# Zero rows under two attentions, and four result buffers in the rule turns of a one-core language tower

## The chip, the cores and the metric

The kernel runs on one core of one Trainium2 chip. The metric is the device time of one execution in microseconds (us), from the profiler's own runs of the whole program; lower is better. All tensors are 32-bit floating point unless a row says otherwise.

## The reference, cut to what matters

A tower of five parts over 16 sequences of 256 tokens with 64 channels (4096 tokens).

```python
h = einsum('bsd,bsde->bse', base[ids], rules[rule_of[ids]])      # 100 rules, each 64 x 64
h = h + attention0(layernorm(h))    # layernorm, qkv, softmax(q k' + rel_bias) * scale, v, proj, layernorm
h = h + lstm_part(layernorm(h))     # 256 recurrent steps
h = h + attention1(layernorm(h))    # scores = softmax((x W) x' / 8), out = scores x
h = h + experts(layernorm(h))       # 64 experts, best two for each token, 64 -> 128 -> 64
```

Channels are 64, so a product over channels has 64 rows of the 128 x 128 array, or 65 where a row of ones carries a bias.

## The kernel before, in words

The program is written engine by engine: in each stage every engine has its own list of instructions, and semaphores tie them together. The stages follow one another with a meeting of all engines between them.

**Front.** The token ids are gathered and a rule is looked up for each (`tokens`). VectorE (DVE) builds masks, clears constants (the memsets of L571 to L582), lays out positions (`route_dve`, whose last instruction is L694), prepares small weights (L304 to L330) and then copies half of the picked rule matrices (L593); ScalarE (ACT) copies the other half (L461). GpSimd (POOL) first gathers 32 tiles of embeddings (L392), then scatters them by rule into `rows_in` (L399), for which it waits for the positions.

**Rule turns.** 22 turns of 512 rows. The queue of SyncE (SP) loads a turn into one of four `xb` (L434) and stores a turn's result from `y64` (L439). `y64` has two buffers, the lower 64 partitions of the two `hT`; the traces name it `hT`. The order on SP is written out: load of turn t, then store of turn t - 4. TensorE (PE) transposes turn t (L732), and multiplies turn t - 2 (L517) before it. ACT copies the transposed rows out (L741). DVE copies the product from PSUM to `y64` (L601); from turn 2 on it waits until the store of turn t - 2 has landed. PE multiplies turn u only when turn u - 2 has been copied (`kept`). The multiplication here has 128 rows already: `picked` holds zeros in its upper 64 rows and `xT` ones.

**First attention** (`attention_in`). One step for each of the 16 sequences, the engines working on neighbouring sequences at once. PE's order in step n: transposes of sequence n (L857), transposes of the output of n - 5 (L865), mixing of n - 2 (L872), query product (L878) and value product (L880) of n, transposes of the probabilities of n - 1 (L888), scores of n (L894). DVE's order: bias and row maximum of the scores of n - 1 (L975), roots (L955 to L957), normalising, mixing, adding back, measuring (L943, L946, L950). L878, L880 and L894 have 65 rows; all the others of PE have 128.

**Second attention** (`attention_out`). Four turns of four sequences each, phase after phase for the four: transposes (L1075, 128 rows), query products (L1078, 64 rows), scores (L1082, 64 rows), transposes of probabilities (L1090, 128 rows), mixing (L1097, 128 rows).

After it come the router, the routing and the expert turns, which the change doesn't touch.

Of the kernel before, what the change touches and what calls it, by code (L numbers as in the profile page):

```python
# [14 lines left out]
P = 128  # L15
ALU = mybir.AluOpType
# [8 lines left out]
DEPTH = 4  # L25
TURN = 4
# [3 lines left out]
SLOTS = 4  # L30
# [91 lines left out]
class Memory:  # L122


    def __init__(self, nc, ctx, s):
        self.nc, self.ctx = nc, ctx

        def sb(name, shape, dt=F32):
            return ctx.enter_context(nc.sbuf_tensor(name, shape, dt))

        NT, C, T, B = s.NT, s.C, s.T, s.B
# [67 lines left out]
        self.hT = [sb(f"hT{k}", [P, TURN, P]) for k in range(2)]  # L199
        self.y64 = [t[0:C, :, :].rearrange("p k (f c) -> p (k f) c", f=2) for t in self.hT]  # L200
        self.yb = [sb(f"yb{k}", [P, TURN, C]) for k in range(2)]
# [14 lines left out]
        self.qkvT = [sb(f"qkvT{k}", [C, C + 1]) for k in range(3)]  # L216
        self.mqk = [sb("mqk0", [C + 1, C + 1]), sb("mqk1", [C, C])]
        self.wvp = sb("wvp", [C + 1, C])
        self.hankel = sb("hankel", [P, 3 * P])
# [5 lines left out]
        self.an = [sb(f"an{k}", [P, 2, C]) for k in range(SLOTS)]  # L225
        self.aT = [sb(f"aT{k}", [C + 1, 2 * P]) for k in range(SLOTS)]
        self.qT = [sb(f"qT{k}", [C + 1, 2 * P]) for k in range(SLOTS)]
        self.v = [sb(f"v{k}", [P, 2, C]) for k in range(SLOTS)]
# [69 lines left out]
def prepare_weights_dve(nc, m, s, dve, pe_done, cp):  # L298

    C, bank = s.C, m.bank  # L300
    link = Link(dve, m)
# [8 lines left out]
    for k in range(3):  # L310
        ins_ = nc.vector.tensor_copy(m.qkvT[k][:], bank[4][0:C, k * 65:(k + 1) * 65])
# [15 lines left out]
    dve.wait_ge(pe_done, 10)  # L327
    link(nc.vector.tensor_scalar(m.mqk[0][:], bank[5][0:C + 1, 0:C + 1], -1.0, None, ALU.mult))
    link(nc.vector.tensor_scalar(m.wvp[:], bank[6][0:C + 1, 0:C], m.scale[0:C + 1, 0:1], None, ALU.mult))
    link(nc.vector.tensor_tensor(m.wvp[C:C + 1, :], m.wvp[C:C + 1, :], m.pbias[C:C + 1, :], ALU.add))  # L330


def tokens(nc, m, s, ins):

    NT, C, R = s.NT, s.C, s.RULES
    HI, LO = s.VOCAB // TABLE_ROW, TABLE_ROW
    turns = s.rule_turns
# [8 lines left out]
    x_in = [m.sem(f"rule_x{k}") for k in range(DEPTH)]  # L346
    y_out = [m.sem(f"rule_y{k}") for k in range(2)]
    turned, copied, multiplied, kept = (m.sem(f"rule_{x}") for x in ("turned", "copied", "multiplied", "kept"))
# [22 lines left out]
    with nc.Block() as block:  # L371
# [30 lines left out]
        def _(sp):  # L402
            sp.dma_start(m.ids[:], ins["x"].rearrange("b (h p) -> (b h) p", p=P)).then_inc(ids_in, 16)
            loads = [(m.qkv[0:s.C, :], ins["L0_attn_qkv_w"]), (m.qkv[s.C:s.C + 1, :], row(ins["L0_attn_qkv_b"])),
                     (m.wp[:], ins["L0_attn_proj_w"]), (m.mqk[1][:], ins["L1_attn_W"]),
                     (m.g1[:], col(ins["L0_attn_ln1_g"])), (m.b1[:], col(ins["L0_attn_ln1_b"])),
# [22 lines left out]
            sp.wait_ge(scattered, 16 * NT)  # L429
            for t in range(turns + DEPTH):  # L430
                if t < turns:
                    if t >= DEPTH:
                        sp.wait_ge(turned, t - DEPTH + 1)
                    sp.dma_start(m.xb[t % DEPTH][:], turn_rows(rows_in, t)).then_inc(x_in[t % DEPTH], 16)  # L434
                if t >= DEPTH:
                    u = t - DEPTH
                    sp.wait_ge(kept, u + 1)
                    rows = rows_out[u * s.TURN_ROWS:(u + 1) * s.TURN_ROWS, :]
                    sp.dma_start(rows.rearrange("(k p) c -> p k c", p=s.RULE_ROWS), m.y64[u % 2][:]).then_inc(y_out[u % 2], 16)  # L439
            for j in range(2):  # L440
                sp.wait_ge(y_out[j], 16 * (turns // 2))

# [84 lines left out]
        def _(dve):  # L527
            link = Link(dve, m)
# [31 lines left out]
            for g in range(NT // GROUP):  # L560
                t = tiles_of(g)
# [4 lines left out]
            for g in range(NT // GROUP):  # L566
                t = tiles_of(g)
# [3 lines left out]
            nc.vector.memset(m.ones_nt[:], 1.0).then_inc(filled, 1)  # L571
            nc.vector.memset(m.eps[:], EPS).then_inc(filled, 1)
            for k in range(SLOTS):
                nc.vector.memset(m.aT[k][C:C + 1, :], 1.0).then_inc(filled, 1)
            for k in range(2):
                nc.vector.memset(m.xT[k][C:P, :, :], 1.0).then_inc(filled, 1)
# [13 lines left out]
            with dve.Fori(0, turns) as i:  # L590
                owners = load_owners(nc, mybir.EngineType.DVE, m, i * (2 * HALF_TURN) + HALF_TURN, HALF_TURN, R)
                for k, e in enumerate(owners):
                    ins_ = nc.vector.tensor_copy(m.picked[0:C, bass.ds(i * (2 * HALF_TURN) + HALF_TURN + k, 1), :].rearrange("d a c -> d (a c)"),  # L593
                                                 m.rules[:, bass.ds(e, 1), :].rearrange("d a c -> d (a c)"))
                ins_.then_inc(picked_v, 1)
            for t in range(turns):
                j = t % 2
                dve.wait_ge(multiplied, t + 1)
                if t >= 2:
                    dve.wait_ge(y_out[j], 16 * (t // 2))  # L600
                nc.vector.tensor_copy(m.y64[j][:], m.bank[2 + j][0:C, :].rearrange("p (k c) -> p k c", k=2 * TURN)).then_inc(kept, 1)  # L601

# [192 lines left out]
def attention_in(nc, m, s, ins):  # L795

    C, B, L = s.C, s.B, s.L
    K = C + 1
# [11 lines left out]
    near = lambda b: m.bank[b % 4]  # L810
# [9 lines left out]
    with nc.Block() as block:  # L820
# [27 lines left out]
        def _(pe):  # L848
            for w in range(2 * WARMERS):
                nc.tensor.matmul(m.bank[7][:], m.ones_b[:], m.mask[:, 0:512], start=True, stop=True)  # L850
            for n in range(B + 6):
# [23 lines left out]
                if exists(n):  # L875
                    aT = m.aT[n % SLOTS]
                    pe.wait_ge(a_copied, n + 1)
                    nc.tensor.matmul(near(n)[0:K, q_at], m.mqk[0][:], aT[0:K, :], start=True, stop=True)  # L878
                    for j in range(HALVES):
                        ins_ = nc.tensor.matmul(near(n)[:, v_at][:, j * C:(j + 1) * C], aT[:, j * P:(j + 1) * P], m.wvp[:],  # L880
                                                start=True, stop=True)
                    ins_.then_inc(projected, 1)
# [8 lines left out]
                if exists(n):  # L891
                    pe.wait_ge(q_copied, n + 1)
                    for j in range(HALVES):
                        ins_ = nc.tensor.matmul(wide(n)[:, j * L:(j + 1) * L], m.qT[n % SLOTS][0:K, j * P:(j + 1) * P],  # L894
                                                m.aT[n % SLOTS][0:K, :], start=True, stop=True)
                    ins_.then_inc(scored, 1)
# [134 lines left out]
def attention_out(nc, m, s, ins):  # L1031
# [16 lines left out]
    with nc.Block() as block:  # L1048
# [17 lines left out]
        def _(pe):  # L1066
# [3 lines left out]
            with pe.Fori(0, turns) as i:  # L1070
# [5 lines left out]
                for k in slots:  # L1076
                    wait_apart(pe, eA, i * (2 * SLOTS) + (2 * k + 2))
                    nc.tensor.matmul(narrow[k][0:C, q_at], mqk[:], m.aT[k][0:C, :], start=True, stop=True).then_inc(mQ, 1)  # L1078
                for k in slots:
                    wait_apart(pe, eQ, n(i, k))  # L1080
                    for j in range(2):
                        ins_ = nc.tensor.matmul(wide[k][:, j * 2 * P:(j + 1) * 2 * P], m.qT[k][0:C, j * P:(j + 1) * P],  # L1082
                                                m.aT[k][0:C, :], start=True, stop=True)
                    ins_.then_inc(mS, 1)
# [17 lines left out]
        def _(dve):  # L1102
            dve.sem_inc(eO, SLOTS)
            with dve.Fori(0, turns) as i:
                for k in slots:
                    dve.wait_ge(mQ, n(i, k))
                    nc.vector.tensor_copy(m.qT[k][0:C, :], narrow[k][0:C, q_at]).then_inc(eQ, 1)
                for k in slots:
# [665 lines left out]
```

## Time and profile before

| what | us |
|---|---|
| median of 3 runs | 995.62 |
| lowest and highest | 993.84, 998.09 |
| the profiled execution's own time | 992.59 |
| its span, first to last instruction | 990.9 |
| front, up to the first scatter | 0 to 49.2 |
| scatter and picks | 49.2 to 93.0 |
| rule turns | 93.0 to 140.0 |
| first attention | 140.0 to 266.1 |
| LSTM | 266.1 to 650.7 |
| its output and norm | 650.7 to 667.2 |
| second attention | 667.2 to 732.3 |
| router and routing | 732.3 to 831.0 |
| expert turns | 831.0 to 940.7 |
| combining | 940.7 to 990.9 |

How to read it: all times within the kernel are microseconds from the first instruction of the profiled execution. The stages follow each other, so that microseconds saved in one stage move all later ones. The clock that a view lists (PEclk) is the granted share of TensorE's 2.4 GHz: 1.00 is 2.4 GHz, 0.50 is 1.2 GHz, and a value between is a mean over a stretch with both.

### The profile page before, as it was taken

To read this page: it belongs to the slowest core of one execution; us is meant where nothing else is said; L and a number is where in the kernel's file an instruction comes from. 1 tells how busy PE (TensorE), PEld (TensorE's weight loads), DVE (VectorE), ACT (ScalarE), POOL (GpSimd) and SP (SyncE) were. 2 spreads that over 40 slices of the span, in tenths; PEclk is the share of its full clock that TensorE was granted. 3 is DMA by queue.
4 is the path that set the end of the run, shared out by engine and by line. 5 is a ranking of instruction groups with operands and counts; after the bars stand their busy time and mean duration, and the time that the engine had idled before them with its cause. 6 is when DMAs were issued, how large, how long until landed. Compare 5 with 4: busy or idle time off the path is not lost. (4 is left out here: it accounts for less than half of the span.)

```text
span 990.9 us, 18700 instructions
## 1 busy us (share of the span) xinstructions
PE 738.9 (75%) x5758; PEld 526.0 (53%) x5763; DVE 582.3 (59%) x2325; ACT 392.4 (40%) x1914; POOL 247.9 (25%) x275
## 2 busy tenths in 40 slices
PE   4602849999488888888888888839968588999800
PEld 3201737788355555555555555526758146999800
DVE  9853326988555555555555555575668653778721
ACT  5061423555355555555555555544532011333200
POOL 7774028400100000000000000000120177707475
PEclk9955975655599999999999999968965556999955
DMA  8921631400020000000000000005000002656512
GB/s 164 89 33 47 142 71 23 97 5 0 38 113 1 2 2 1 2 1 1 2 2 1 2 2 1 2 1 86 0 0 1 5 26 73 152 131 150 124 33 52
DMA packets 103156, 41.47 MB, mean 42 GB/s; under 512 B 92488, under 2 KB 98859, under 8 KB 102443
## 3 DMA queue, kind: packets, MB, share of 16 engines
q1 hardware_dynamic: 70010, 23.74, 10.7%
q0 software_dynamic: 7168, 7.35, 5.4%
q10 hardware_dynamic: 25906, 9.47, 3.6%
q8 instruction: 38, 0.62, 0.3%
q14 instruction: 34, 0.28, 0.1%
HBM read 20.35 MB, written 20.19 MB: 41 GB/s over the span
## 5 line engine op out<-in xcount | busy, mean ns | idle before, releaser
L1227 PE MATMUL bank<-mask,ones_b 128*64 128x512 bf16 x832 | 228.6, 390 | 0.0
L1215 PEld LDWEIGHTS bank<-ring,wh 128*64 128x64 f32 x2048 | 140.1, 138 | 160.6 <-DVE ring L1307 160.6
L1215 PE MATMUL bank<-ring,wh 128*64 128x16 f32 x2048 | 164.9, 213 | 47.8 <-DVE ring L1307 47.8
L1062 POOL TENSOR_TENSOR an<-xc,rstd 128x128 f32 x16 | 6.3, 400 | 439.8 <-POOLq L1057 398.0
L1301 DVE TENSOR_TENSOR terms<-forget,bank 64x16 f32<-64x16 f32 x256 | 44.4, 173 | 100.5 <-ACT forget L1242 95.9
L1242 ACT ACTIVATE forget<-bank 64x16 f32<-64x16 f32 x256 | 45.5, 178 | 134.7 <-PE bank L1215 134.7
L741 ACT COPY xT<-bank 64x256 f32<-64x256 f32 x144 | 53.0, 368 | 114.1 <-PE bank L732 49.0
L1307 DVE TENSOR_TENSOR ring<-emit,tanc 64x16 f32<-64x16 f32 x256 | 42.7, 167 | 63.3 <-ACT tanc L1251 63.3
L1227 PEld LDWEIGHTS bank<-mask,ones_b 128*64 128x64 bf16 x832 | 71.0, 109 | 16.4 <-issue 6.6
L1565 POOL DMA_INDIRECT rows_in<-xc,pos_i x64 | 62.6, 978 | 68.1 <-POOLq L1520 48.9
L1304 DVE TENSOR_TENSOR_SCAN bank<-factors,terms 64x32 f32<-64x32 f32 x256 | 59.6, 233 | 15.1 <-ACT terms L1246 0.3
L732 PE MATMUL bank<-ident,xb 128*128 128x128 f32 x144 | 30.4, 296 | 49.6 <-DMA xb<-rows_in 49.6
L1251 ACT ACTIVATE tanc<-bank 64x16 f32<-64x16 f32 x256 | 46.4, 181 | 46.9 <-DVE bank L1304 46.6
L1603 PE MATMUL bank<-xT,w 65*128 65x128 f32 x392 | 55.0, 283 | 0.6 <-ACT xT L741 0.2
L1200 PE MATMUL bank<-span,wi 65*64 65x128 f32 x264 | 54.6, 292 | 0.9 <-PEq L820 0.9
L1603 PEld LDWEIGHTS bank<-xT,w 65*128 65x128 f32 x392 | 47.6, 191 | 5.1 <-issue 3.3
L1629 PE MATMUL bank<-late,hT 128*128 x384 | 48.2, 268 | 0.0
L1629 PEld LDWEIGHTS bank<-late,hT 128*128 128x128 f32 x384 | 46.7, 192 | 0.0
L1246 ACT ACTIVATE terms<-bank 64x16 f32<-64x16 f32 x256 | 45.8, 179 | 0.1
L1244 ACT ACTIVATE factors<-bank 64x16 f32<-64x16 f32 x256 | 45.8, 179 | 0.0
L732 PEld LDWEIGHTS bank<-ident,xb 128*128 128x128 f32 x144 | 17.8, 164 | 52.3 <-issue 50.7
L1248 ACT ACTIVATE emit<-bank 64x16 f32<-64x16 f32 x256 | 45.5, 178 | 0.1
(266 smaller groups left out, 1441.4 us busy)
## 6 DMA issues: line engine op xcount, KB each, us to landing
xb<-rows_in SPq DMA_DIRECT2D x74, 128.0 KB, 2.6
rows_out<-yb ACTq DMA_DIRECT2D x48, 128.0 KB
rows_in<-place SPq DMA_DIRECT2D x2, 1792.0 KB, 8.0
rows_in<-xc ACTq DMA_DIRECT2D x3, 1024.0 KB, 6.3
rows_out<-hT SPq DMA_DIRECT2D x22, 128.0 KB, 2.7
late<-in_L_ffn_W SPq DMA_DIRECT2D x1, 2048.0 KB
span<-in_L_tok_rule_transform SPq DMA_DIRECT2D x1, 1600.0 KB, 24.1
rows_in<-xc,pos_i POOLq DMA_INDIRECT x64, 2.1
```

The source lines that it names most:

```text
L732: ins = nc.tensor.transpose(m.bank[j][:, a * P:(a + 1) * P], rows[:, 2 * a:2 * a + 2, :].rearrange("p k c -> p (k c)"), m.ident[:])
L741: nc.scalar.copy(m.xT[j][0:s.C, odd:TURN:2, :], src).then_inc(copied, 1)
L1200: nc.tensor.matmul(gate_bank(q, k)[0:C, 0:AHEAD * B], m.wi[:, q * C:(q + 1) * C], m.xseq[:, first], start=True, stop=False, skip_group_che ...
L1215: nc.tensor.matmul(gate_sums(q, k), m.wh[:, q * C:(q + 1) * C], m.ring[:, (k - 1) % RING, :], start=False, stop=True, skip_group_check=Tru ...
L1227: nc.tensor.matmul(m.bank[2 * (w % 3)][C:P, :], m.ones_b[:, 0:C], m.mask[:, 0:512], start=True, stop=True, skip_group_check=True)
L1244: nc.scalar.activation(m.factors[:, :, 1], gate_sums(1, k), ACT.Sigmoid).then_inc(entered, 1)
L1246: nc.scalar.activation(m.terms[:, :, 0], gate_sums(2, k), ACT.Tanh).then_inc(entered, 1)
L1251: nc.scalar.activation(m.tanc[:], m.cells[:, :, 1], ACT.Tanh).then_inc(tanned, 1)
L1304: nc.vector.tensor_tensor_scan(m.cells[:].rearrange("c b t -> c (b t)"), m.factors[:].rearrange("c b t -> c (b t)"), m.terms[:].rearrange( ...
L1565: pool.indirect_dma_start(rows_in, index, m.xc[:, t, :], None).then_inc(scattered[which], 16)
L1603: ins_ = nc.tensor.matmul(m.bank[2 + k2][:, k * P:(k + 1) * P], m.w1[k2][:, k, :], m.xT[k2][0:C + 1, k, :], start=True, stop=True)
L1629: ins_ = nc.tensor.matmul(m.bank[4 + k2][:, k * C:(k + 1) * C], m.hT[k2][:, k, :], m.w2_all[:, bass.ds(owners[k], 1), :].rearrange("h a c ...
```

## The change

The operands of the 64- and 65-row products of both attentions become 128 rows high. `mqk`, `wvp`, `aT` and `qT` get 128 partitions, the rows above the data are cleared once in the front with memsets on DVE (four small ones and eight of 64 x 256), and the products read all 128 rows. The results are the same sums with zeros added. The query product of the second attention gets a 65th output column, which is zero, so that the copy of `qT` clears the row of ones from its operand.

In the rule turns `y64` gets four buffers (the upper 64 partitions of the two `hT` as well), the store of turn u is placed after the load of turn u + 6 in SP's order, where it stood after that of turn u + 4, and DVE's copy waits for the store of four turns ago.

```diff
-        self.y64 = [t[0:C, :, :].rearrange("p k (f c) -> p (k f) c", f=2) for t in self.hT]
+        self.y64 = [t[half * C:(half + 1) * C, :, :].rearrange("p k (f c) -> p (k f) c", f=2) for half in range(2) for t in self.hT]
...
-        self.mqk = [sb("mqk0", [C + 1, C + 1]), sb("mqk1", [C, C])]
-        self.wvp = sb("wvp", [C + 1, C])
+        self.mqk = [sb(f"mqk{k}", [P, C + 1]) for k in range(2)]
+        self.wvp = sb("wvp", [P, C])
...
-        self.aT = [sb(f"aT{k}", [C + 1, 2 * P]) for k in range(SLOTS)]
-        self.qT = [sb(f"qT{k}", [C + 1, 2 * P]) for k in range(SLOTS)]
+        self.aT = [sb(f"aT{k}", [P, 2 * P]) for k in range(SLOTS)]
+        self.qT = [sb(f"qT{k}", [P, 2 * P]) for k in range(SLOTS)]
...
-    y_out = [m.sem(f"rule_y{k}") for k in range(2)]
+    KEPT, LAG = 4, 6
+    y_out = [m.sem(f"rule_y{k}") for k in range(KEPT)]
...
-            for t in range(turns + DEPTH):
+            for t in range(turns + LAG):
                 if t < turns:
                     if t >= DEPTH:
                         sp.wait_ge(turned, t - DEPTH + 1)
                     sp.dma_start(m.xb[t % DEPTH][:], turn_rows(rows_in, t)).then_inc(x_in[t % DEPTH], 16)
-                if t >= DEPTH:
-                    u = t - DEPTH
+                if t >= LAG:
+                    u = t - LAG
                     sp.wait_ge(kept, u + 1)
                     rows = rows_out[u * s.TURN_ROWS:(u + 1) * s.TURN_ROWS, :]
-                    sp.dma_start(rows.rearrange("(k p) c -> p k c", p=s.RULE_ROWS), m.y64[u % 2][:]).then_inc(y_out[u % 2], 16)
+                    sp.dma_start(rows.rearrange("(k p) c -> p k c", p=s.RULE_ROWS), m.y64[u % KEPT]).then_inc(y_out[u % KEPT], 16)
...
+            for pad in (m.wvp[C:P, :], m.mqk[0][C:P, :], m.mqk[1][C:P, :], m.mqk[1][0:C, C:C + 1]):
+                link(nc.vector.memset(pad, 0.0))
             for k in range(SLOTS):
+                link(nc.vector.memset(m.aT[k][C:P, :], 0.0))
                 nc.vector.memset(m.aT[k][C:C + 1, :], 1.0).then_inc(filled, 1)
+                link(nc.vector.memset(m.qT[k][C:P, :], 0.0))
...
-                if t >= 2:
-                    dve.wait_ge(y_out[j], 16 * (t // 2))
-                nc.vector.tensor_copy(m.y64[j][:], m.bank[2 + j][0:C, :].rearrange("p (k c) -> p k c", k=2 * TURN)).then_inc(kept, 1)
+                if t >= KEPT:
+                    dve.wait_ge(y_out[t % KEPT], 16 * (t // KEPT))
+                nc.vector.tensor_copy(m.y64[t % KEPT], m.bank[2 + j][0:C, :].rearrange("p (k c) -> p k c", k=2 * TURN)).then_inc(kept, 1)
...
-                    nc.tensor.matmul(near(n)[0:K, q_at], m.mqk[0][:], aT[0:K, :], start=True, stop=True)
+                    nc.tensor.matmul(near(n)[0:K, q_at], m.mqk[0][:], aT[:], start=True, stop=True)
...
-                        ins_ = nc.tensor.matmul(wide(n)[:, j * L:(j + 1) * L], m.qT[n % SLOTS][0:K, j * P:(j + 1) * P],
-                                                m.aT[n % SLOTS][0:K, :], start=True, stop=True)
+                        ins_ = nc.tensor.matmul(wide(n)[:, j * L:(j + 1) * L], m.qT[n % SLOTS][:, j * P:(j + 1) * P],
+                                                m.aT[n % SLOTS][:], start=True, stop=True)
...
-                    nc.tensor.matmul(narrow[k][0:C, q_at], mqk[:], m.aT[k][0:C, :], start=True, stop=True).then_inc(mQ, 1)
+                    nc.tensor.matmul(narrow[k][0:C + 1, q_at], mqk[:], m.aT[k][:], start=True, stop=True).then_inc(mQ, 1)
...
-                        ins_ = nc.tensor.matmul(wide[k][:, j * 2 * P:(j + 1) * 2 * P], m.qT[k][0:C, j * P:(j + 1) * P],
-                                                m.aT[k][0:C, :], start=True, stop=True)
+                        ins_ = nc.tensor.matmul(wide[k][:, j * 2 * P:(j + 1) * 2 * P], m.qT[k][:, j * P:(j + 1) * P],
+                                                m.aT[k][:], start=True, stop=True)
...
-                    nc.vector.tensor_copy(m.qT[k][0:C, :], narrow[k][0:C, q_at]).then_inc(eQ, 1)
+                    nc.vector.tensor_copy(m.qT[k][0:C + 1, :], narrow[k][0:C + 1, q_at]).then_inc(eQ, 1)
```

## Rows read from the trace of the kernel before

**Rows 1.** The page's 40 slices of the span: granted clock, tenths

```profile
PEclk9955975655599999999999999968965556999955
```

**Rows 2.** Tile hT (y64) up to 330 us: what DVE waited for, and landings

```profile
  DMA rows_out<-hT: 23.0, 17
...
DMA to landing us min/median/max: 2.6/2.7/4.0
```

**Rows 3.** Timeline of the rule turns: start us, us, engine line, [idle before <-releaser]

```profile
98.33 0.44 PE L732 MATMUL bank<-ident,xb 128*128 128x128 f32 x2
...
99.78 0.44 PE L732 MATMUL bank<-ident,xb 128*128 128x128 f32 x2
...
130.90 0.44 PE L732 MATMUL bank<-ident,xb 128*128 128x128 f32 x2
...
134.15 1.12 PE L517 MATMUL bank<-late,xT 128*64 128x64 f32 x16 [1.74 <-DVE hT L601]
136.71 0.68 DVE L601 COPY hT<-bank 64x512 f32<-64x512 f32 x1 [2.10 <-DMA rows_out<-hT]
```

**Rows 4.** The same timeline, SP's queue: one store issue

```profile
118.15 0.61 SPq L439 DMA_DIRECT2D rows_out<-hT  x1
```

**Rows 5.** The page's DMA issues: the loads, KB each, median us to landing

```profile
xb<-rows_in SPq DMA_DIRECT2D x74, 128.0 KB, 2.6
```

**Rows 6.** Timelines of the front, DVE and POOL, and PE's first rule turn

```profile
26.38 0.27 DVE L581 MEMSET wh<- 64x256 f32 x1
...
45.04 0.18 DVE L694 CAST pos_i<-pos_f 128x32 int32<-128x32 f32 x1
...
49.21 1.01 POOL L399 DMA_INDIRECT rows_in<-h,pos_i  x1 [0.30 <-issue]
...
88.31 1.05 DVE L593 COPY late<-span  x4 [0.74 <-issue]
...
93.00 0.29 PEld L732 LDWEIGHTS bank<-ident,xb 128*128 128x128 f32 x2 [44.80 <-issue]
```

**Rows 7.** Windows of the first attention: length, busy of PE, PEld, DVE, ACT, POOL, clock, DMA

```profile
186.30:193.00 6.70, 4.97 (x37) 4.10 (x36) 6.25 (x35) 3.92 (x15) 0.58 (x2) 1.00 0.66 144
193.10:244.20 51.10, 50.74 (x200) 43.26 (x199) 43.25 (x235) 25.43 (x87) 0.00 (x0) 0.50 0.12 24
```

**Rows 8.** Timeline of the first attention: three starts of DVE's step, a wait of PE

```profile
191.56 0.14 PEld L865 LDWEIGHTS bank<-ident,xc 128*64 128x64 f32 x2 [1.98 <-DVE xc L968]
...
192.16 0.42 DVE L975 CUSTOM_DVE_ANT_0 place<-bank,relbias 128x256 f32<-128x256 f32 x1
...
203.81 0.42 DVE L975 CUSTOM_DVE_ANT_0 place<-bank,relbias 128x256 f32<-128x256 f32 x1
...
243.49 0.42 DVE L975 CUSTOM_DVE_ANT_0 place<-bank,relbias 128x256 f32<-128x256 f32 x1 [0.78 <-PE bank L894]
```

**Rows 9.** Windows of the second attention, columns as in rows 7

```profile
688.10:694.60 6.50, 6.50 (x16) 4.58 (x14) 2.73 (x7) 2.64 (x11) 0.00 (x0) 0.50 0.00 0
694.60:698.20 3.60, 3.60 (x19) 3.60 (x18) 3.19 (x9) 2.73 (x7) 0.00 (x0) 0.50 0.00 0
698.30:718.60 20.30, 19.13 (x122) 14.25 (x122) 12.23 (x33) 9.22 (x33) 3.20 (x8) 1.00 0.00 0
718.80:724.80 6.00, 6.00 (x15) 4.25 (x13) 2.58 (x6) 2.62 (x11) 0.00 (x0) 0.50 0.00 0
```

**Rows 10.** Timeline of the second attention: query products and scores of turns 1, 2, 3

```profile
685.55 2.25 PE L1078 MATMUL bank<-aT,mqk 64*64 64x256 f32 x8
...
687.73 6.95 PE L1082 MATMUL bank<-aT,qT 64*128 64x256 f32 x16
...
702.76 2.25 PE L1078 MATMUL bank<-aT,mqk 64*64 64x256 f32 x8
...
704.94 3.72 PE L1082 MATMUL bank<-aT,qT 64*128 64x256 f32 x16
...
716.01 2.25 PE L1078 MATMUL bank<-aT,mqk 64*64 64x256 f32 x8
```

More of the change, by code:

```diff
@@ L327, in prepare_weights_dve @@
     dve.wait_ge(pe_done, 10)
-    link(nc.vector.tensor_scalar(m.mqk[0][:], bank[5][0:C + 1, 0:C + 1], -1.0, None, ALU.mult))
-    link(nc.vector.tensor_scalar(m.wvp[:], bank[6][0:C + 1, 0:C], m.scale[0:C + 1, 0:1], None, ALU.mult))
+    link(nc.vector.tensor_scalar(m.mqk[0][0:C + 1, :], bank[5][0:C + 1, 0:C + 1], -1.0, None, ALU.mult))
+    link(nc.vector.tensor_scalar(m.wvp[0:C + 1, :], bank[6][0:C + 1, 0:C], m.scale[0:C + 1, 0:1], None, ALU.mult))
     link(nc.vector.tensor_tensor(m.wvp[C:C + 1, :], m.wvp[C:C + 1, :], m.pbias[C:C + 1, :], ALU.add))
@@ L404, in _ @@
             loads = [(m.qkv[0:s.C, :], ins["L0_attn_qkv_w"]), (m.qkv[s.C:s.C + 1, :], row(ins["L0_attn_qkv_b"])),
-                     (m.wp[:], ins["L0_attn_proj_w"]), (m.mqk[1][:], ins["L1_attn_W"]),
+                     (m.wp[:], ins["L0_attn_proj_w"]), (m.mqk[1][0:C, 0:C], ins["L1_attn_W"]),
                      (m.g1[:], col(ins["L0_attn_ln1_g"])), (m.b1[:], col(ins["L0_attn_ln1_b"])),
@@ L434, in _ @@
                     sp.dma_start(m.xb[t % DEPTH][:], turn_rows(rows_in, t)).then_inc(x_in[t % DEPTH], 16)
-                if t >= DEPTH:
-                    u = t - DEPTH
+                if t >= LAG:
+                    u = t - LAG
                     sp.wait_ge(kept, u + 1)
                     rows = rows_out[u * s.TURN_ROWS:(u + 1) * s.TURN_ROWS, :]
-                    sp.dma_start(rows.rearrange("(k p) c -> p k c", p=s.RULE_ROWS), m.y64[u % 2][:]).then_inc(y_out[u % 2], 16)
-            for j in range(2):
-                sp.wait_ge(y_out[j], 16 * (turns // 2))
+                    sp.dma_start(rows.rearrange("(k p) c -> p k c", p=s.RULE_ROWS), m.y64[u % KEPT]).then_inc(y_out[u % KEPT], 16)
+            for j in range(KEPT):
+                sp.wait_ge(y_out[j], 16 * len(range(j, turns, KEPT)))
         @block.scalar
```

## The prediction, as it went on record

> **What bounds the kernel now.** I read the page first, its row of granted clock over the 40 slices [rows 1]: one slice is 24.8 us. The first attention (slices 6 to 10, the first being 0) and the stretch from 650 to 835 us are not at the full level, while the LSTM and the expert turns are. The stages follow each other, so each of the stages that the change touches can be read alone, and what it gains goes into the total whole.
>
> Rule turns: the tile view of the results [rows 2] says that DVE's copy stood idle 23.0 us, 17 times, for the landing of a store that takes 2.7 us. The timeline [rows 3] shows what that does to PE: two transposes start at 98.33 and 99.78 in a stretch without waits (1.45 us a turn), but from turn 3 at 98.33 to turn 21 at 130.90 it takes 32.57 us for 18 turns, 1.81 us a turn. At the end the product waits 1.74 us for the copy of two turns before, and the last copy 2.10 us for a store. The bound is the ring of two buffers: copy, issue, landing, next copy of the same buffer.
>
> First attention: from 193.1 to 244.2 PE is busy 50.74 of 51.1 us at 0.50, 1.2 GHz [rows 7]; the stretch before it, at 1.00, has it busy 4.97 of 6.7. DVE's step begins with the scores; the starts [rows 8] are 11.65 us apart for the two steps after the fast stretch (5.82 each, DVE having no wait of its own) and 39.68 us apart for the next six (6.61 each, PE setting the pace). So PE at 1.2 GHz is the bound, but DVE stands close behind it.
>
> Second attention: one phase follows another on PE. From 688.1 to 694.6 it runs only scores with 64 rows, at 0.50 throughout; from 694.6 to 698.2, still at 0.50, mostly transposes with 128 rows, and from 698.3 the clock is 1.00 [rows 9]. The 16 score products take 6.95 us in turn 1 and 3.72 in turn 2, and turn 1 lasts 702.76 - 685.55 = 17.21 us against 716.01 - 702.76 = 13.25 [rows 10].
>
> **The change part by part.**
>
> *Rule turns.* The copy of turn u now waits for the store of u - 4. That store is issued behind the load of turn u + 2, which waits for the transposes of u - 2, about 1.5 us before the product of u - 3 is done. With 1.45 us a turn, the product of u ends 5.9 us after the transposes of u - 2 begin (3 x 1.45 + 1.5). In that time go the transposes (0.44), the load's issue and the store's issue and landing (0.6 + 2.7, with the landing counted from the issue's start [rows 2, 4]): 3.8 us. So 2.1 us of slack; the wait is gone. What comes next? SP issues two DMAs a turn, 2 x 0.61 = 1.22 us [rows 4], under 1.45. Behind a store that waits for `kept` stand the loads: before, a late copy held up the load; now the store at the head is of turn t - 6, whose copy is long done, and the only wait left in that queue is `turned` of t - 4. A load takes 2.6 us [rows 5]; four turns give 5.8 us, slack some 2.5. The longest landing of a store was 4.0 [rows 2], which either slack takes. So PE's own 1.45: the last transposes come at 98.33 + 18 x 1.45 = 124.4 instead of 130.90, 6.5 us. At the end the 1.74 us of the product and some 1.3 of the copy's wait (its product ends at 135.27, the copy begins at 136.71) go: 3.0. Together 9.5. Bounds: 0, if the turns find another bound at 1.81, and 10. Moving the last stores costs nothing, since each is issued as soon as its copy is made.
>
> *Memsets.* Eight of 64 x 256, 0.27 us each [rows 6] and a link of about 0.04, and four small ones at no more than that: 2.5 to 3.7 us, say 3.2, on DVE in front of routing. Two things hide them. POOL is busy with its gathers until it scatters at 49.21, and the positions are ready at 45.22: 4.0 us. PE's first rule turn begins at 93.00, when its load lands, and needs DVE's picks, done at 89.36: 3.6 us [rows 6]. The scatter, not DVE, sets the end. Cost 0; without cover it would be 3.2, and at the upper price 0.1. Behind the links on DVE nothing else queues that isn't in these two chains.
>
> *Padding, price.* A product's rows don't lengthen it in this trace: 128-row and 65-row products alternate in the first attention with no idle time of PE (50.74 of 51.1 [rows 7]). The 65th column of the second attention's query product adds one column in 64 to the load, below 0.1 us in all. Cost 0.
>
> *Padding, gain: the second attention.* Of PE's work the rows say this: at the same level of clock and with PE busy all the time, a stretch of only 64-row products stayed at 0.50 and one of 128-row products led to 1.00 [rows 9]. I take it that rows count, rows of zeros too: in the rule turns half of what is streamed into the products is zeros, and the slice from 99 to 124 us stands at 9 tenths or more [rows 1]. Then turn 1 and turn 3, the one with the score stretch at 0.50 from 718.8 (6.0 us busy of 6.0, as in turn 1), become like turn 2: 2 x (17.21 - 13.25) = 7.9 us. The lower bound is 0.
>
> *Padding, gain: the first attention.* PE at 2.4 GHz would need far less than 6.61 us a step, so DVE's 5.82 comes next. From 203.81 to 243.49 six steps: five at 5.82, and one in which DVE no longer measures a new sequence (0.6 less), 34.3 us against 39.7: 5.4 us [rows 8]. Steps before 193 are partly DVE's already (POOL's gathers run beside); the first three are PE's and give 0 to 0.8 each. Against it: when DVE sets the pace PE idles (1.98 us in one step [rows 8]), and after such an idle the clock fell in the trace of before at 193.1 [rows 7]. It need not stay high, though: the two steps after the fall still took 5.82, for PE was ahead. I take 6.0, bounds 0 and 7.8.
>
> Sum: 9.5 + 7.9 + 6.0 = 23.4 us. The profiled execution took 992.59 us (span 990.9 and 1.7 around it); it becomes 969.2. The median of the three runs, 995.62, is 3.0 above that execution, so 972.2; I say 972.
>
> **The skill against the trace.** The row shows PE busy 99% of 51 us with the clock at 1.2 GHz all the while [rows 7]. The Trainium skill, TensorE: Matmul & The Clock Gate, "Part 1: The HAM clock gate", has it that sustained activity of the engine releases the throttle, and speaks of busy-ness, not of rows. By that page padding a busy engine changes nothing (rival A); by the rows of the second attention the height of the operands matters. The trace disagrees with the page, so I follow the rows.
>
> **The rivals.**
>
> A. *Zero rows don't move the clock.* The first attention was as busy as PE can be and stayed at 0.50, so perhaps it isn't rows but something that padding leaves alone, such as the kind of product or whether the numbers are zero. For it: in the rule turns only the streamed rows are zero, the loaded ones are ones; in the attentions both are zero, which no row of before shows. Then only the rule turns gain: 995.6 - 9.5 = 986.
>
> B. *The first attention gives nothing.* DVE's chain and the falls of the clock after PE's idle times keep a step at 6.6. For it: the fall at 193.1. 995.6 - 9.5 - 7.9 = 978.
>
> C. *The rule turns find another bound.* Loads and stores now run closer together; if landings grow or SP's queue needs 1.65 us a turn, the gain is 18 x (1.81 - 1.65) + 3.0 = 5.9 at best and with the end's waits kept 3: 995.6 - 4.5 - 13.9 = 977.
>
> D. *Slower: loads of weights no longer hidden.* With the operands 128 rows high each padded load covers the whole array, and might have to wait for the product before it. In the two attentions 32 + 64 + 64 and 32 + 64 = 256 such loads; two loads take 0.29 us [rows 6], so 0.15 each: 38 us, and 995.6 - 9.5 + 38 = 1024. It decides from 0.09 us a load on (23.4 / 256). Against it: 16 transposes and more of 128 rows in 3.6 us with PEld busy 3.60 under PE busy 3.60 [rows 9], so 128-row loads do run under 128-row products. By the Trainium skill, same page, "What overlaps and what doesn't", a load overlaps a running product only where their row groups differ, which would speak for D; the trace disagrees for full-height ones.
>
> **How the numbers follow.** Forecast 0.56, A 0.16, B 0.12, C 0.13, D 0.03. The forecast's own range is 967 to 976 (bounds of the first attention's gain and 2 us of scatter between runs; the runs of before lie 4.3 apart). With B and C it reaches 979; A, at 986, has to be in for 8 in 10 to be safe, so 966 to 987, which leaves out D and little else. About 0.5% (5 us) is what a measurement of this kernel can tell from no change. Forecast, A, B and C all lie beyond it; slower is D, 0.03; within 0.5% only if A comes with a rule ring that gains half, 0.03. Faster 0.94.
>
> **What would show it.** Rule turns: no wait of L601 for its store, transposes 1.45 us apart, the stage 37.5 us instead of 47. Front: first scatter still near 49.2, first rule turn near 93.0. Second attention: clock 1.00 in all four turns, score products 3.7 us each time, stage 57 us instead of 65. First attention: granted clock well above 0.55, DVE's steps 5.8 to 6.2, stage 120 us instead of 126. The prediction is wrong if the clock of 128-row stretches full of zeros stays at 0.50 (A), if PEld or PE shows gaps before the padded products (D), or if SP's queue is seen issuing loads late (C).

## The result, and the profile after

The changed kernel takes 964.81 us (median of 4 runs, 962.95 to 966.45). The kernel before, run beside it, takes 994.73 (4 runs, 986.66 to 998.09). The ratio is 0.971, with a 95% interval of 0.965 to 0.977: faster by 2.9%. The forecast was 972 and the range began at 966, so the time lies 1.2 us outside it, on the fast side. Medians are over all executions; ratios and their intervals, here and below, leave out those that took over 1.5% longer than the fastest of the same kernel.

The profiled execution of the changed kernel took 966.13 us (span 964.4), against 992.59 before: 26.5 less. The stages, all from the timelines of the two:

| stage | before | after | difference | predicted |
|---|---|---|---|---|
| front, up to the first scatter | 49.2 | 50.6 | +1.4 | 0 |
| scatter and picks | 43.8 | 43.8 | 0 | 0 |
| rule turns | 47.0 | 37.5 | -9.5 | -9.5 |
| first attention | 126.1 | 116.4 | -9.7 | -6.0 |
| LSTM, its output and norm | 401.3 | 401.3 | 0 | 0 |
| second attention, up to the router's first work | 65.7 | 57.6 | -8.1 | -7.9 |
| the rest | 257.8 | 257.1 | -0.7 | 0 |

The page's slices of granted clock (24.1 us each) answer to [rows 1]. Slices 6 to 9 stood at 5 or 6 and now stand at 7 to 9, and the second attention's (26 to 29) rose as well.

```profile
PEclk9955978897699999999999999968965557999955
```

**Rule turns.** The tile view of the results, up to 330 us, answers to [rows 2]. The line of DVE's waits for stores is gone, and DVE's copy now waits for PE alone:

```profile
  PE bank L518: 20.8, 22
...
DMA to landing us min/median/max: 2.6/2.9/3.9
```

The timeline answers to [rows 3]: from turn 3 at 100.18 to turn 21 at 126.16 it takes 25.98 us for 18 turns, 1.44 each, where it was 1.81.

```profile
100.18 0.44 PE L737 MATMUL bank<-ident,xb 128*128 128x128 f32 x2
...
101.63 0.44 PE L737 MATMUL bank<-ident,xb 128*128 128x128 f32 x2
...
126.16 0.44 PE L737 MATMUL bank<-ident,xb 128*128 128x128 f32 x2
```

**Windows** of the two attentions, and of stretches in them. The columns are those of [rows 7]: start:end, length, busy of PE, PEld, DVE, ACT and POOL, granted clock, DMA share, GB/s.

```profile
132.00:248.30 116.30, 76.64 (x423) 59.88 (x424) 92.69 (x503) 56.68 (x187) 37.90 (x48) 0.79 0.13 28
...
151.10:168.10 17.00, 12.32 (x88) 10.63 (x88) 14.90 (x81) 9.21 (x35) 14.09 (x19) 1.00 0.11 25
168.20:171.50 3.30, 3.30 (x14) 2.94 (x13) 3.02 (x16) 2.40 (x8) 2.81 (x4) 0.50 0.13 30
...
219.40:233.00 13.60, 9.67 (x66) 7.63 (x66) 12.52 (x71) 8.57 (x30) 0.00 (x0) 1.00 0.00 0
...
656.40:707.30 50.90, 47.07 (x297) 37.51 (x295) 34.94 (x96) 25.14 (x92) 4.82 (x13) 1.00 0.15 22
```

And the same view of the kernel before: the whole first attention, and two early stretches of it, DVE's first three steps and the next three, which the rows shown ahead of the prediction leave out.

```profile
140.00:266.10 126.10, 103.82 (x423) 84.16 (x424) 94.13 (x503) 56.10 (x187) 37.89 (x48) 0.55 0.12 26
...
155.08:172.84 17.76, 17.30 (x66) 14.37 (x65) 11.96 (x62) 8.35 (x30) 14.85 (x19) 0.50 0.10 23
172.84:192.16 19.32, 17.59 (x84) 14.86 (x83) 17.64 (x91) 9.70 (x33) 11.80 (x17) 0.65 0.25 57
```

The same six steps in the changed kernel:

```profile
147.01:161.16 14.15, 12.99 (x80) 10.97 (x78) 11.25 (x62) 8.65 (x31) 11.72 (x16) 0.86 0.11 23
161.16:180.67 19.51, 11.42 (x68) 9.46 (x69) 18.15 (x92) 9.46 (x32) 14.94 (x20) 0.91 0.11 23
```

The same 423 instructions keep PE busy 76.64 us instead of 103.82, with the same DVE work (92.69 and 94.13). The mean clock rises from 0.55 to 0.79, yet it isn't 1.00 throughout: between 151 and 233 us stretches of 10 to 17 us at 1.00 alternate with ones of 3.3 us at 0.50. In the stretches at 1.00 PE is busy 59 to 72% and DVE 88 to 93%: DVE is the bound. In 3.3 us at 0.50 PE is busy all the time, but DVE still 3.02 of 3.30 us, so that little is lost. In the second attention the clock is 1.00 from 656.4 to the end, where two of four turns had a score phase at 0.50 [rows 9].

**First attention, step by step.** DVE's starts answer to [rows 8]:

```profile
151.79 0.42 DVE L980 CUSTOM_DVE_ANT_0 place<-bank,relbias 128x256 f32<-128x256 f32 x1 [1.38 <-PE bank L899]
...
155.75 0.42 DVE L980 CUSTOM_DVE_ANT_0 place<-bank,relbias 128x256 f32<-128x256 f32 x1
...
161.16 0.42 DVE L980 CUSTOM_DVE_ANT_0 place<-bank,relbias 128x256 f32<-128x256 f32 x1
...
186.49 0.42 DVE L980 CUSTOM_DVE_ANT_0 place<-bank,relbias 128x256 f32<-128x256 f32 x1
...
221.42 0.42 DVE L980 CUSTOM_DVE_ANT_0 place<-bank,relbias 128x256 f32<-128x256 f32 x1
```

From 186.49 to 221.42 there are six steps of 5.82 us. The first steps start at 147.01, 151.79, 155.75 and 161.16: 4.78, 3.96 and 5.41 us. Before, they started at 155.08, 160.38, 166.57 and 172.84: 5.30, 6.19 and 6.27. The three steps after them took 19.3 us (172.84 to 192.16) and take 19.5 (161.16 to 180.67).

**Second attention.** Query products and scores, answering to [rows 10], turns counted from 0: the scores of turn 1 take 3.62 us (6.95 before), and turn 1, from its query products to those of turn 2, lasts 13.10 (681.32 - 668.22), where it was 17.21.

```profile
657.31 3.62 PE L1087 MATMUL bank<-aT,qT 128*128 128x256 f32 x16
...
668.22 2.31 PE L1083 MATMUL bank<-aT,mqk 128*65 128x256 f32 x8
...
670.36 3.62 PE L1087 MATMUL bank<-aT,qT 128*128 128x256 f32 x16
...
681.32 2.25 PE L1083 MATMUL bank<-aT,mqk 128*65 128x256 f32 x8
```

**Front.** The rows that answer to [rows 6]:

```profile
28.09 0.27 DVE L579 MEMSET qT<- 64x256 f32 x1
...
49.56 0.18 DVE L699 CAST pos_i<-pos_f 128x32 int32<-128x32 f32 x1
...
50.61 1.00 POOL L400 DMA_INDIRECT rows_in<-h,pos_i  x1 [1.84 <-issue]
```

The last positions are ready at 49.7 instead of 45.2, and the first scatter starts at 50.61 instead of 49.21. DVE's first instruction behind the memsets (the copy of `count`) comes at 30.82 instead of 27.07, 3.75 later. Most of the other 0.8 arises on PE: a pair of its products for the positions (100 x 400) takes 1.54 us until some 45.3 in this trace and until some 39.5 before, and 0.83 from then on, as after a rise of the clock. The granted clock of the view reads 1.00 on both sides of that point, so here it doesn't show what PE ran at.

### The profile page after: what moved, and what is told of

The parts are those of the page before. It is cut to its first block and busy times, and to the rows that moved or that the text cites. A ratio compares the mean times of both kernels' runs of the same rounds, so it can differ in the third digit from the quotient of the medians.

```text
span 964.4 us, 18711 instructions
## 1 busy us (share of the span) xinstructions
PE 702.1 (73%) x5758; PEld 495.4 (51%) x5763; DVE 583.3 (60%) x2337; ACT 391.7 (41%) x1914; POOL 247.4 (26%) x275
## 5 line engine op out<-in xcount | busy, mean ns | idle before, releaser
L1253 ACT ACTIVATE emit<-bank 64x16 f32<-64x16 f32 x256 | 45.3, 177 | 0.1
L1686 DVE COPY w<-late 65x128 f32 x200 | 34.8, 239 | 14.5 <-issue 13.2
```

## The experiments

Where nothing else is said, an experiment starts from the changed kernel.

### One half of the change each

`rule_alone` is the kernel before with the changes to `y64`, `y_out`, the order on SP and DVE's wait, and nothing of the padding. `padding_alone` is the changed kernel with these undone:

```diff
-    KEPT, LAG = 4, 6
-    y_out = [m.sem(f"rule_y{k}") for k in range(KEPT)]
+    y_out = [m.sem(f"rule_y{k}") for k in range(2)]
...
-                if t >= KEPT:
-                    dve.wait_ge(y_out[t % KEPT], 16 * (t // KEPT))
+                if t >= 2:
+                    dve.wait_ge(y_out[j], 16 * (t // 2))
```

> Only the rule turns of the change, no padding and no memsets. Theory (the parts add up): the stage goes from 47.0 to 37.5 us, the front stays at 93.0, both attentions as before but for where the clock happens to rise, so 9.5 us below the kernel before, about 985, and first scatter at 49.2. Rival (the gain of the rule turns needs the clock or is eaten by later stages): less than 5 us.

> Only the padding with its memsets, rule turns as before. Theory (rows count for the clock, zeros too): second attention 57.6 us instead of 65.7, first 115 to 117 instead of 125.4, front 1.4 us later: 15 to 17 us below the kernel before, about 978. Rival (the clock levels seen after the change are an accident of where the stages fall in time, moved by the rule turns): the second attention again has stretches at 0.50 in its score products, and the gain is under 5 us.

`rule_alone`: 987.88 us (10 runs, three at 975.6 to 976.2 and seven at 986.1 to 994.6) against 996.56 for the kernel before (19 runs, 987.44 to 1004.37), ratio 0.989 (0.983 to 0.995). Its windows: rule turns, first attention, second attention.

```profile
92.90:130.00 37.10, 33.00 (x396) 27.44 (x396) 15.03 (x22) 16.15 (x44) 0.00 (x0) 0.95 0.66 150
130.00:257.40 127.40, 107.62 (x424) 87.01 (x424) 94.84 (x503) 56.35 (x187) 37.84 (x48) 0.54 0.13 26
658.20:728.20 70.00, 66.82 (x312) 50.61 (x312) 36.76 (x96) 29.44 (x100) 6.25 (x16) 0.75 0.19 31
```

`padding_alone`: 972.01 us (4 runs, 970.80 to 973.04), ratio 0.979 (0.972 to 0.985). Windows of its two attentions:

```profile
140.40:256.10 115.70, 78.14 (x424) 60.94 (x424) 92.84 (x503) 56.90 (x188) 37.91 (x49) 0.80 0.14 28
657.20:714.50 57.30, 52.69 (x312) 39.81 (x312) 35.34 (x96) 28.51 (x100) 6.26 (x16) 0.96 0.23 37
```

Each half has its own gain without the other: the rule stage takes 37.1 us up to the next stage's first instruction, 36.6 up to the last landing as the 47.0 before was counted, and the attentions take 115.7 and 57.3 without the new ring. In medians the ring is worth 996.56 - 987.88 = 8.7 us (a rough number, with runs so far apart) and the padding 24.6. Their sum, 33.3, is above the 29.9 of the whole change, but so do the four medians of the kernel before differ, by 3.6 us (993.43 to 997.03). The padding's share is well above the forecast's 13.9. Rival A, by which padding gives nothing, falls, and so does D.

### The memsets without the products

`memsets_alone` has the old ring, the tall operands and their memsets, and products that read 64 or 65 rows.

```diff
-                    nc.tensor.matmul(near(n)[0:K, q_at], m.mqk[0][:], aT[:], start=True, stop=True)
+                    nc.tensor.matmul(near(n)[0:K, q_at], m.mqk[0][0:K, :], aT[0:K, :], start=True, stop=True)
```

(the value, score and second attention's products in the same way)

> Only the twelve memsets, with the products reading 64 and 65 rows as before and the rule turns as before. Theory (they cost what the front shows: positions 4.5 us later, of which 4.0 are covered): first scatter near 50.6, first rule turn near 94.4, so 1.4 us above the kernel before. Rival (the memsets are wholly hidden and the 1.4 us is scatter of the gathers): 0 to 0.3 us. A difference this small may not show in the total; the starts in the profile decide.

999.29 us (10 runs, 988.29 to 1003.82), ratio 1.002 (0.997 to 1.007). The windows of its attentions, and the first scatter:

```profile
140.10:269.00 128.90, 111.32 (x424) 91.27 (x424) 94.36 (x503) 56.08 (x187) 37.91 (x48) 0.50 0.12 25
670.40:736.00 65.60, 61.73 (x312) 46.34 (x312) 36.27 (x96) 29.17 (x100) 6.27 (x16) 0.82 0.20 33
```

```profile
49.64 1.01 POOL L399 DMA_INDIRECT rows_in<-h,pos_i  x1 [0.88 <-issue]
```

With the zeros in place but not read, the clock stays at 0.50 through the whole first attention. It is the rows that the products read, not the clearing or the layout. The scatter is 0.4 us later than in [rows 6], where 1.4 was expected, and the total doesn't show it.

### The padding of one attention each

`first_padded` leaves the second attention's products at 64 rows, `second_padded` the first one's at 65; both have the new ring.

```diff
-                    nc.tensor.matmul(narrow[k][0:C + 1, q_at], mqk[:], m.aT[k][:], start=True, stop=True).then_inc(mQ, 1)
+                    nc.tensor.matmul(narrow[k][0:C, q_at], mqk[0:C, 0:C], m.aT[k][0:C, :], start=True, stop=True).then_inc(mQ, 1)
```

> The changed kernel with the second attention's products back at 64 rows (the memsets and the rule turns stay). Theory (each padding acts on its own stage): first attention as in the changed kernel, 115 to 117 us, second again with stretches at 0.50, 66 us and more, about 8 to 10 us above the changed kernel, 973 to 975. Its runs should scatter more than the changed kernel's 4 us, since the clock in the second attention depends again on where its stretches fall. Rival (the first attention's padding carries little, the second's the most): 980 or more.

> The changed kernel with the first attention's products back at 65 rows. Theory: second attention 57.6 us at 1.00 throughout, first back at 125 to 129 us with PE busy at 0.50, so 10 to 13 us above the changed kernel, 975 to 978, and runs that scatter by some 5 us. Rival (what I had forecast for the first attention, 6.0 us): about 971.

`first_padded` takes 978.05 us (4 runs, 968.65 to 979.50), ratio 0.981 (0.972 to 0.991), and `second_padded` 975.42 (4 runs, 974.25 to 977.90), ratio 0.982 (0.975 to 0.990), beside a kernel before at 997.03 (7 runs). Windows of the two attentions, first of `first_padded`:

```profile
130.80:248.70 117.90, 78.28 (x424) 61.43 (x425) 93.51 (x503) 56.45 (x188) 37.87 (x49) 0.78 0.13 28
649.40:719.40 70.00, 66.74 (x312) 50.56 (x312) 36.78 (x96) 29.44 (x100) 6.26 (x16) 0.75 0.19 31
```

then of `second_padded`:

```profile
132.40:257.60 125.20, 103.91 (x424) 83.34 (x424) 93.65 (x503) 56.34 (x187) 37.98 (x48) 0.55 0.13 26
658.50:715.90 57.40, 52.55 (x312) 39.71 (x312) 35.36 (x96) 28.51 (x100) 6.29 (x16) 0.96 0.23 37
```

Each padding acts on its own stage alone. The stage without it has the time that it has without any padding: 125.2 to 128.9 for the first attention, 65.6 to 70.0 for the second. So rival B falls: the first attention gives its part, by 7 to 13 us. `second_padded` came out as expected, `first_padded` 3 us above it.

The second attention's 65.6 or 70.0 us can be told from its score phases. With 64 rows they take 3.72 us in some of the four turns and 6.6 to 6.9 in the others: in two of four in the profiles of the kernel before and of `memsets_alone`, in three of four in those of `rule_alone` and `first_padded`. A turn is about 4 us longer with it (17.21 against 13.25 [rows 10]). With 96 or 128 rows none of the 36 score phases in nine profiles is long. So this isn't an accident of where one stage falls in time.

### 96 rows instead of 128

```diff
-                    nc.tensor.matmul(near(n)[0:K, q_at], m.mqk[0][:], aT[:], start=True, stop=True)
+                    nc.tensor.matmul(near(n)[0:K, q_at], m.mqk[0][0:96, :], aT[0:96, :], start=True, stop=True)
```

(all padded products in the same way)

> The changed kernel with all padded products reading 96 rows instead of 128 (the second attention from 64, the first from 65). Theory (the clock follows the height of the operands step by step): part of the gain, the second attention with or without stretches at 0.50 from execution to execution, 966 to 975 with more scatter. Rival (any padding past the data will do, or only the full height does): 964.8 without scatter, or 985 as with the rule turns alone.

973.02 us (4 runs, 969.39 to 976.77), ratio 0.978 (0.969 to 0.986). Windows of the two attentions:

```profile
133.20:258.90 125.70, 101.38 (x424) 82.06 (x424) 95.19 (x503) 56.24 (x187) 37.96 (x48) 0.60 0.13 26
660.00:717.40 57.40, 52.81 (x312) 39.80 (x312) 35.35 (x96) 28.51 (x100) 6.28 (x16) 0.95 0.23 37
```

In the profiled execution the second attention has its whole gain and the first has none of it: from 190 to 240 us PE is busy all the time at 0.50. So it isn't full height as such: in one stage 96 rows do, in the other they didn't. But the profiled execution, at 975.68 us and a mean clock of 0.829, is one of the two longer ones. The two others, at 970.35 and 969.39 with 0.839 and 0.840, have no trace, and may hold part of the first attention's gain.

### The ring: how many buffers, how late a store

```diff
-    KEPT, LAG = 4, 6
+    KEPT, LAG = 4, 4
```

> The changed kernel with the store of turn u behind the load of turn u + 4 again, four buffers kept. Theory (both are needed: a store that waits for its copy at the head of the queue holds up the loads behind it): turns longer than 1.45 us, about 1.5 to 1.6, stage 39 to 41 us instead of 37.5, total 966 to 968. Rival (the buffers alone do it, since the wait of the copies was the bound): 37.5 us, total 964.8.

968.10 us (4 runs), ratio 0.974 (0.966 to 0.981). The rule stage takes 40.0 us (93.89 to 133.92), 1.57 a turn. The views of waits, SP's queue, us, times and the longest; first of this kernel, then of the changed one:

```profile
SPq L440 <- DVE hT L606: 11.8, 17, 3.2
...
SPq L435 <- PE bank L737: 7.3, 13, 1.2
```

```profile
SPq L440 <- DVE hT L606: 8.6, 13, 1.4
...
SPq L435 <- PE bank L737: 5.7, 6, 2.4
```

DVE waits for no store here. But a store placed two turns earlier stands at the head of SP's queue until its copy is made, and holds up the load behind it. PE's timeline has the price, two late loads:

```profile
107.02 0.41 PE L737 MATMUL bank<-ident,xb 128*128 128x128 f32 x2 [0.73 <-DMA xb<-rows_in]
...
116.64 0.41 PE L737 MATMUL bank<-ident,xb 128*128 128x128 f32 x2 [0.79 <-DMA xb<-rows_in]
```

They make up 1.5 of the 2.5 us by which the stage is longer than the changed kernel's 37.5. Most of the rest is the clock, which rose a turn later in this execution.

```diff
-    KEPT, LAG = 4, 6
+    KEPT, LAG = 2, 6
```

> The changed kernel with two result buffers again, the store of turn u still behind the load of turn u + 6. Theory from the times of the changed kernel: counted from the transposes of turn t, the store of t - 2 lands after 0.4 + 0.6 + 2.7 us, the copy of t ends at 4.4, and the product of t + 2, which waits for it, would begin at 4.7 anyway. The copies wait for their stores (some 0.8 us each), yet the turns stay at 1.45 us, the stage at 37.5 to 39, the total at 964.8 to 966: then it was the order of the queue and not the number of buffers. Rival (the ring of two is the bound, as the prediction had it): 1.8 us a turn, stage 45 to 47, total 973.

976.25 us (4 runs) beside a kernel before at 993.43 (11 runs), ratio 0.986 (0.979 to 0.993). The rule stage takes 46.6 us, as before the change (47.0). The tile view of the results, the timeline of DVE, and that of SP's queue:

```profile
  DMA rows_out<-hT: 17.9, 13
...
DMA to landing us min/median/max: 2.6/2.7/3.8
```

```profile
106.53 0.68 DVE L606 COPY hT<-bank 64x512 f32<-64x512 f32 x1 [0.64 <-DMA rows_out<-hT]
...
110.09 0.68 DVE L606 COPY hT<-bank 64x512 f32<-64x512 f32 x1 [0.75 <-DMA rows_out<-hT]
```

```profile
107.23 0.61 SPq L440 DMA_DIRECT2D rows_out<-hT  x1
```

My theory for this run, that the order alone does the work, fell; its rival held. The copy at 106.53 ends at 107.21, its store is issued at 107.23 and lands some 2.7 later, and the next copy of that buffer starts at 110.09: 3.56 us for two turns, 1.8 a turn. Nothing placed in the queue can shorten that. Four buffers take it away and gain 7 us (47.0 to 40.0), and only then are the later stores worth something more (40.0 to 37.5, of which 1.5 by the waits for loads). The total, 4.2 us above that of `padding_alone`, which has two buffers and the old order, is not explained by the rule stage: it takes 46.0 us there.

### The clearing moved from DVE to ACT

ACT idles in the front. It writes the zeros by copying a tile's zeros, and DVE waits for them before it prepares the weights:

```diff
-            for pad in (m.wvp[C:P, :], m.mqk[0][C:P, :], m.mqk[1][C:P, :], m.mqk[1][0:C, C:C + 1]):
-                link(nc.vector.memset(pad, 0.0))
...
+            for pad in pads:
+                lo = 0 if pad is pads[3] else C
+                nc.scalar.copy(pad, m.xc[lo:lo + C, 0, 0:1].to_broadcast([C, pad.shape[1]])).then_inc(padded, 1)
...
+            dve.wait_ge(padded, 16)
```

It was run once beside the halves and once beside the changed kernel itself:

> The whole change, but the twelve cleared areas and the four rows of ones are written by ScalarE, which stands idle from about 20 to 48 us, and VectorE waits for them only before it prepares the small weights. Theory (the memsets delay routing past the gathers): first scatter back at 49.2, first rule turn near 93, 1.4 us below the changed kernel, about 963.4. Rival (the first rule turn is set by something else): no change, 964.8.

> The cleared areas on ScalarE once more, on the same chip as the changed kernel. Theory: first scatter 49.1, 1.0 to 1.5 us below the changed kernel. Rival: no difference beyond 0.5 us.

> The changed kernel as it is, beside the next one on the same chip: 963 to 966, first scatter 50.2 to 50.6.

The first time 963.27 us (4 runs), ratio 0.970 (0.964 to 0.976). The second time 964.83 (6 runs, 964.55 to 966.08), ratio 0.974 (0.969 to 0.979), and `changed_again` 964.82 (6 runs, 963.73 to 968.44), ratio 0.975 (0.969 to 0.980). The first scatter, on ACT's version and on the changed kernel run again:

```profile
49.05 1.01 POOL L401 DMA_INDIRECT rows_in<-h,pos_i  x1 [0.30 <-issue]
...
92.90:130.60 37.70, 34.15 (x396) 28.28 (x396) 15.03 (x22) 16.17 (x44) 0.00 (x0) 0.91 0.65 147
```

```profile
49.70 1.00 POOL L400 DMA_INDIRECT rows_in<-h,pos_i  x1 [0.92 <-issue]
...
93.50:130.50 37.00, 33.27 (x396) 27.55 (x396) 15.02 (x22) 16.15 (x44) 0.00 (x0) 0.95 0.66 150
```

The scatter is back where it was before the change, and the rule turns begin 0.6 us earlier, but both stages end at 130.5 or 130.6: the earlier one runs more of its first turns at 0.50 (mean clock 0.91 against 0.95). No total tells the two apart.

## Why the prediction was wrong, point by point

**Rule turns: right, by mechanism and size.** 9.5 us predicted, 9.5 in the profile. The turn takes PE's own 1.44 us, no copy waits for a store, and both parts are needed. The slack that the prediction gave the loads is needed: with the stores two turns earlier two loads are late. Rival C falls.

**Rows of zeros move the clock: right.** Only the height that the products read (and the zero 65th column of the second attention's query product) differs between `memsets_alone` and `padding_alone`, and the mean clock of the first attention goes from 0.50 to 0.80, the second's from 0.82 to 0.96. The Trainium skill, TensorE: Matmul & The Clock Gate, "Part 1: The HAM clock gate", explains the released throttle by sustained activity; the trace disagrees with a reading of that as busy time, since PE was busy 99% of 51.1 us at 0.50 with 65-row products among the others [rows 7] and is busy 72% of 17 us at 1.00 with 128. Height alone isn't a rule either, as the expert turns in the last section show.

**Second attention: right.** 7.9 predicted, 8.1 in the profile. That the two agree so closely is partly luck: 7.9 is two long score phases, and two of the other three profiles with 64 rows here have three, where the gain is some 12.4 us (70.0 to 57.6).

**No cost of taller loads: right.** The scores take 3.62 us for 16 products against 3.72 in [rows 10], and PE is busy 92% of its stretch at 1.00. D asked for 38 us and no part of it is there.

**The step that failed: the size of the first attention's term.** I took 6.0 us with an upper bound of 7.8, and it measured 9.7. Three stretches make it up. The eight steps that follow the one at 192.16 (before) and at 180.67 (after) took 51.3 us and take 45.9: 5.4, the forecast's number. The last stretch, from 243.49 to 266.1 before and from 226.57 to 248.35 after, gives 0.8, where I had put 0. The six steps before (155.08 to 192.16, 147.01 to 180.67) took 37.1 and take 33.7: 3.4, where I had put 0.6.

The windows of these six steps say where. The first three took 17.8 us and take 14.2: 3.6 us. I had called them PE's, rightly (busy 17.30 of 17.76 us, at 0.50, with DVE at 11.96), but priced them at 0 to 0.8 each, as if a step could not fall below 5.82. It can there: DVE has fewer tasks while the pipeline fills, and the steps fall to 4.8 and 4.0. The other three, which I had called "partly DVE's already", took 19.3 us and take 19.5: they give nothing. PE was busy there most of the time too (17.59 of 19.32), but so was DVE (17.64, and 18.15 of 19.51 after). Whether POOL's gathers beside it make DVE's steps longer than 5.82 there, no run tests. How much the first three steps give differs between executions: they take 13.8 to 16.0 us in the eight profiles with this padding and 17.8 to 18.4 in the four without any in this stage.

**The second one: a distance carried over.** The profiled execution of before lay 3.0 us under its median, and I added those 3.0 to the sum. That of after lies 1.3 above its own. These 4.3 us are more than half of the miss (972.2 - 964.8 = 7.4; the other 3.1 are gains beyond the forecast of 3.7 in the first attention, 0.2 in the second and 0.7 in the rest, less the 1.4 of the front, from the table). No run shows that such a distance carries over. It goes with the clock of one execution, and the change alters just that: the unpadded kernel's 19 executions beside `padding_alone` run from 987.44 us at a mean clock of 0.817 to 1004.37 at 0.798, the four of `padding_alone` from 970.80 to 973.04 at 0.855 to 0.857. Part of that spread shows in the profiles: without padding the second attention takes 65.6 or 70.0 us and the first 125.2 to 128.9, with it 57.3 to 57.6 and 115.7 to 117.9. One long score phase more or less is 4 us of it. Where the rest of the spread arises is open, since most executions have no trace. So the medians show more gain from the padding (24.6 us) than the two profiles do (17.8).

**The memsets: cover too short, but nothing lost that a total shows.** They cost 3.75 us on DVE, the upper bound, and positions moved by 4.5, against a cover of 4.0. The first scatter moved by 0.4 to 1.4 us in the nine profiles with the memsets on DVE. On ACT this goes away, and the total stays.

## What to carry to other kernels

Look for stretches in which TensorE is busy nearly all the time and still granted 1.2 GHz: there its operands are worth padding with zero rows, and the next engine's step time, read stretch by stretch, is what is left of the stage. Price a clock change step by step: a busy TensorE is not enough where the next engine is as busy (the three steps that gave nothing), and the next engine's floor is the work that it has in that step, not its usual step (the three that gave 3.6 us). When a change removes a state that varies from run to run, the profile's distance to the median goes with it, and the gain in medians exceeds that between two profiles. With a ring, write down the loop of copy, issue and landing for one buffer and divide it by the number of buffers: what stands in the queue matters only below that.

## What the hardware showed that I had not expected

In these two stages the granted clock depends on how high the operands are, and 128 rows aren't always needed: with 96 rows the second attention ran at a mean of 0.95 and took 57.4 us, as with 128, but the first, in the one execution profiled, at 0.60 and 125.7 us, near the 0.55 and 125.2 of 65 rows.

Products of 65 rows don't by themselves hold the clock down. The kernel before has a stretch of its expert turns at 1.00 with PE busy 79.68 of 80 us, and products of 65 rows are 43.8 us of it, nearly as large a share as in the first attention at 0.50 (30.7 of 50.74 us from 193.1 to 244.2):

```profile
850.00:930.00 80.00, 79.68 (x695) 76.18 (x695) 63.93 (x230) 28.15 (x77) 44.45 (x47) 1.00 0.64 145
```

```profile
L1603 PE MATMUL bank<-xT,w 65*128 65x128 f32 x311 | 43.8, 284 | 0.3
```

The clock was at 1.00 there before these products began, behind 5.6 us of products with 128 rows (from 830.8 to 836.4). Whether that is the difference, no run tests.

The time of an unpadded kernel varies by 17 us in 996 with the clock granted in that execution, without any change in its program, and that of one with both paddings by 2 to 5 (4 to 6 runs each). And in the first attention the clock alternates between 1.00 and 0.50 even with all operands at 128 rows, with PE busy the whole of the stretches of 3.3 us at 0.50, which costs next to nothing while DVE sets the pace.
